# Edge attention and the layers behind it in one program, with shared chain semaphores and the last softmax in column halves

### Which function is being tuned?

```python
def _L2_gnn_ref(H, W_lin, W_val, a, W_out, A0, src, dst):
    Xq = (H @ W_lin.T).reshape(bt, n, h, dh)          # queries, 4 heads of 64
    Xv = (H @ W_val.T).reshape(bt, n, h, dh)          # values
    e = jnp.einsum('behd,hd->beh', jax.nn.leaky_relu(Xq[:, src] + Xq[:, dst], 0.2), a)
    e = e + jnp.log(A0[src, dst] + EPS)[None, :, None]
    e_t = e.transpose(1, 0, 2)
    m = jax.ops.segment_max(e_t, src, num_segments=n)
    ex = jnp.exp(e_t - m[src])
    attn = ex / jax.ops.segment_sum(ex, src, num_segments=n)[src]
    Y = segment_sum(attn[..., None] * Vt, src, num_segments=n)   # Vt = Xv[:, dst]
    return Y.reshape(bt, n, d) @ W_out.T

def _L3_gnn_ref(features, A, W1, b1, W2, b2):
    _, U = jnp.linalg.eigh(L_norm)                    # of the 64x64 Laplacian
    agg = jnp.einsum('mn,bnd->bmd', U.T, features)
    out = jax.nn.relu(agg @ W1 + b1) @ W2 + b2
    return jnp.einsum('nm,bmd->bnd', U, out)
```

### What was edited?

The edge stage and the last stage become one block, each engine running the first's instructions and then the second's. The block of the first layers ends without GpSimd's drain, and after it the semaphores are cleared without a barrier of all engines. Each engine's chain of dependent instructions (VectorE's, GpSimd's) now counts on one semaphore through the whole kernel. VectorE builds the first two splits of queries before it copies the last group of values. In the last quarter, reciprocal, product, transposes and both splits of the weights go by column halves. The loads and clears of the last stage wait for the last dot products; ScalarE converts its weights between the last exponential and the last `attn_hi`; VectorE makes the first two pairs before the last `attn_lo`.

```diff
-class Seq:
+class Chain:
+    def __init__(self, sem):
+        self.sem, self.n = sem, 0
+class Seq:
-    def __init__(self, eng, sem):
-        self.eng, self.sem, self.n = eng, sem, 0
+    def __init__(self, eng, chain):
+        self.eng, self.chain, self.sem = eng, chain, chain.sem
     def add(self, instruction):
         instruction.then_inc(self.sem, 1)
-        self.n = self.n + 1
+        self.chain.n = self.chain.n + 1
...
# first_layers, VectorE, end
+            dve.wait_ge(qd, 2)
+            queries_ready(dve)
             values(LAST)
# edge_attention
-        stack = ...
         leaky = low.leaky + [sb(f"leaky{i}", [P, C, E]) for i in range(len(low.leaky), RING)]
+        stack = ...
...
# ScalarE, end
                 exponent(QUARTS - 1)
-                weights_hi(QUARTS - 1)
+            weights_ready(act)
+            for n, part in enumerate(COLUMN_HALVES):
+                weights_hi(QUARTS - 1, n, part)
...
+        def queries_ready(dve):
+            build(dve, 0)
+            build(dve, 1)
...
# VectorE, end
                 total(QUARTS - 1)
-                inverse(QUARTS - 1, 0)
-                inverse(QUARTS - 1, 1)
-                weights(QUARTS - 1)
-                weights_lo(QUARTS - 1)
-                dve.wait_ge(low, QUARTS)
+            for n in range(2):
+                inverse(QUARTS - 1, n)
+                weights(QUARTS - 1, slice(n * E // 2, (n + 1) * E // 2))
+            pairs_ready(dve)
+            for n, part in enumerate(COLUMN_HALVES):
+                weights_lo(QUARTS - 1, n, part)
...
# TensorE, end
-                turn(QUARTS - 1)
+            turn(QUARTS - 1, 0, range(EC // 2))
+            turn(QUARTS - 1, 1, range(EC // 2, EC))
# attention_and_spectral, SyncE
+            sp.wait_ge(scored["dotted"], B // 4)
                 sp.dma_start(wo_raw, ...).then_inc(w_in, 16)
# GpSimd
+            pool.wait_ge(scored["dotted"], B // 4)
                 p.memset(b1r[:, :], 0.0).then_inc(cleared, 1)
...
+            pool.wait_ge(scored["low"], QUARTS + 1)
                 low(w[1][:, :, :], wo_raw, w[0][:, :, :])
...
+        def pairs_ready(dve):
+            dve.sem_inc(summed, DEPTH)
+            build(dve, 0)
+            build(dve, 1)
# TensorE
+            pe.wait_ge(scored["high"], QUARTS + 1)
+            pe.wait_ge(scored["low"], QUARTS + 1)
                 for i in range(PRODUCTS):
...
# network
-    def stage(function, *args):
-        ...
-        result = function(nc, sem, *args)
-        nc.clear_and_free_semaphores(own)
-        nc.all_engine_barrier()
-        return result
...
+                with nc.Block(no_gpsimd_drain=True) as block:
+                    ...                       # layers[0..4]; VectorE gets queries_ready
+                nc.clear_and_free_semaphores(of_layers)
...
+                with nc.Block() as block:
+                    @block.sync
+                    def _(sp):
+                        edges[0](sp)
+                        last[0](sp)
+                    ...                       # the same for the other engines
+                nc.clear_and_free_semaphores(of_edges + of_last)
+                nc.all_engine_barrier()
```

More of the change, by code:

```diff
@@ L105, in step @@
     def step(self, v, dve, s, i):
-        n, sem = s.n, s.sem
+        n, sem = s.chain.n, s.sem
         at = slice(i + 1, i + 2)
@@ L114, in step @@
         dve.wait_ge(sem, n + 3)
-        s.n = n + 3
+        s.chain.n = n + 3
     def tail(self, v, s):
@@ L228, in back_update @@
                                          ALU.mult, ALU.add))
-        s.eng.wait_ge(s.sem, s.n)
+        s.wait()
         for h in range(h0, 2):
@@ L263, in rows_of_tridiagonal @@
             s.add(v.tensor_copy(rows[n * q:(n + 1) * q, 0:2, :], rows[0:q, 0:2, :]))
-        dve.wait_ge(s.sem, s.n)
+        s.wait()
 class Laplacian:
@@ L1227, in edge_attention @@
         ac, apad = sb("acol", [P, C]), low.apad
+        leaky = low.leaky + [sb(f"leaky{i}", [P, C, E]) for i in range(len(low.leaky), RING)]
         stack = [[sb(f"stack{i}{n}", [P, TWO, D], F32R) for n in range(2)] for i in range(STACKS)]
-        leaky = low.leaky + [sb(f"leaky{i}", [P, C, E]) for i in range(len(low.leaky), RING)]
         ps_g = [ctx.enter_context(nc.psum_tensor(f"sc_g{i}", [P, C, E], F32)) for i in range(GATHERS)]
@@ L1232, in edge_attention @@
         ev.place(xq[0:N, 6 * E:8 * E])
-        ev_chain, ev_pool, squares, norms = (sem("ev_" + n) for n in ("chain", "pool_chain", "squares", "norms"))
+        squares, norms = (sem("ev_" + n) for n in ("squares", "norms"))
         EV_AT = {8: 0, 11: 1, 15: 2, 16: 3, 19: 4, 23: 5, 24: 6, 27: 7}
         score, top, tops, ex, run, tot = (xq[:, n * E:(n + 1) * E] for n in range(6))
-        load, zero, placed, stacked, gathered, leaked, dotted, work, diff, exped, weighed, turned, high, low = (
-            sem("sc_" + n) for n in ("load", "zero", "placed", "stack", "gathered", "leaky", "dot", "softmax_chain", "less_maximum",
+        load, zero, placed, stacked, gathered, leaked, dotted, diff, exped, weighed, turned, high, low = (
+            sem("sc_" + n) for n in ("load", "zero", "placed", "stack", "gathered", "leaky", "dot", "less_maximum",
@@ new lines, in edge_attention, with on_sync, on_gpsimd, on_scalar @@
+        COLUMN_HALVES = (slice(0, EC // 2), slice(EC // 2, EC))
+        def on_sync(sp):
+            sp.dma_start(ac[:, :], acol).then_inc(load, 16)
+        def on_gpsimd(pool):
+            pool.memset(apad[:, :, :], 0.0).then_inc(zero, 1)
+            ev.inverse_norm(nc.gpsimd, Seq(pool, c["pool_chain"]), squares).then_inc(norms, 1)
+        def on_scalar(act, weights_ready):
+            a = nc.scalar
+            def weights_hi(q, n=0, part=slice(0, EC)):
+                act.wait_ge(turned, q + n + 1)
+                a.activation(attn[0][:, part, q * P:(q + 1) * P], ps_s[(q + n) % 2][:, :].rearrange("p (k e) -> p k e", k=EC)[:, part],
+                             ACT.Copy).then_inc(high, 1)
+            def exponent(q):
+                act.wait_ge(diff, q + 1)
+                a.activation(ex, top, ACT.Exp).then_inc(exped, 1)
+            for b in range(B):
+                act.wait_ge(gathered, b + 1)
+                if b >= RING:
+                    act.wait_ge(dotted, (b - RING) // 4 + 1)
+                a.activation(leaky[b % RING][:, :, :], ps_g[b % GATHERS][:, :, :], ACT.Prelu, alpha=SLOPE).then_inc(leaked, 1)
+                q, at = b // PER_Q - 1, b % PER_Q
+                if q >= 0 and at == 12:
+                    exponent(q)
+                if q >= 0 and at == PER_Q - 1:
+                    weights_hi(q)
+            exponent(QUARTS - 1)
+            weights_ready(act)
+            for n, part in enumerate(COLUMN_HALVES):
+                weights_hi(QUARTS - 1, n, part)
@@ new lines, in queries_ready, with on_vector, maximum, total @@
+        def queries_ready(dve):
+            build(dve, 0)
+            build(dve, 1)
+        def on_vector(dve, pairs_ready):
+            v = nc.vector
+            s = Seq(dve, c["vector_chain"])
+            def maximum(q):
+                dve.wait_ge(dotted, (q + 1) * SLOTS)
+                s.after(v.tensor_tensor(score, ps_s[q % 2][:, :], m["log_adj"][:, :], ALU.add))
+                s.after(v.tensor_tensor_scan(top, m["drop_start"][:, :], score, -BIG, ALU.add, ALU.max))
+                s.after(v.tensor_tensor_scan(tops[:, ::-1], m["drop_last"][:, ::-1], top[:, ::-1], -BIG, ALU.add, ALU.max))
+                v.tensor_tensor(top, score, tops, ALU.subtract).then_inc(diff, 1)
+            def total(q):
+                dve.wait_ge(exped, q + 1)
+                s.after(v.tensor_tensor_scan(run, m["keep_start"][:, :], ex, 0.0, ALU.mult, ALU.add))
+                s.after(v.scalar_tensor_tensor(tops, run, -1.0 / BIG, m["drop_last"][:, :], ALU.mult, ALU.mult))
+                s.after(v.tensor_tensor_scan(tot[:, ::-1], m["keep_last"][:, ::-1], tops[:, ::-1], 0.0, ALU.mult, ALU.add))
+            def inverse(q, part):
+                h = slice(part * E // 2, (part + 1) * E // 2)
+                s.after(v.reciprocal(run[:, h], tot[:, h]))
+            def weights(q, part=slice(0, E)):
+                v.tensor_tensor(tops[:, part], ex[:, part], run[:, part], ALU.mult).then_inc(weighed, 1)
+            def weights_lo(q, n=0, part=slice(0, EC)):
+                dve.wait_ge(high, q + n + 1)
+                hi, lo = (z[:, part, q * P:(q + 1) * P] for z in attn)
+                v.tensor_tensor(lo, ps_s[(q + n) % 2][:, :].rearrange("p (k e) -> p k e", k=EC)[:, part], hi.bitcast(F32),
+                                ALU.subtract).then_inc(low, 1)
+            dve.wait_ge(load, 16)
+            dve.wait_ge(zero, 1)
+            for k in range(C):
+                for half in range(2):
+                    h = slice(half * DH, (half + 1) * DH)
+                    o = 2 * k + half
```

(206 more changed lines are left out.)

677 lines of the change are left out of this document (224 added, 453 removed).

### What did one profiled run look like?

One profiled execution on the slowest core, in us unless ns is written; L12 is line 12 of the kernel. 1 busy time (PEld: TensorE's weight loads), 2 busy tenths in 40 slices (PEclk: granted clock), 3 DMA queues, 4 the chain that ended last, 5 costly groups with the idle time before them and its releaser, 6 DMA issues. The chain is left out here.

```text
span 1994.4 us, 32224 instructions
## 1 busy us (share of the span) xinstructions
PE 1899.6 (95%) x11545; PEld 1606.7 (81%) x11545; DVE 1511.0 (76%) x3963; ACT 1150.1 (58%) x1791; POOL 653.2 (33%) x1672
## 2 busy tenths in 40 slices
PE   7999999999999999999999999999799899699996
PEld 7888888888899999988877778867699344579895
DVE  7888875666666677888888889868565688889575
ACT  5555555455455454544444367667575788457675
POOL 2444431323224342000000066466442000108775
PEclk9999999999999999999999999999799999899898
DMA  3111001001000000010000053122221000014022
GB/s 119 33 32 65 1 1 43 1 1 43 1 1 1 1 1 1 1 43 0 1 1 0 1 173 108 43 64 91 69 75 54 1 1 1 11 38 133 14 75 85
DMA packets 61534, 71.13 MB, mean 36 GB/s; under 512 B 3767, under 2 KB 55102, under 8 KB 61374
## 3 DMA queue, kind: packets, MB, share of 16 engines
q1 hardware_dynamic: 61374, 69.07, 10.8%
HBM read 43.90 MB, written 25.17 MB: 35 GB/s over the span
## 5 line engine op out<-in xcount | busy, mean ns | idle before, releaser
L2041 ACT ACTIVATE l_gates<-l_acc,l_b 128x512 f32<-128x512 f32 (+1 forms) x408 | 240.0, 620 | 84.4 <-PE l_acc L475 82.5
L473 PE MATMUL l_acc<-l_x_hi,l_w1x_hi 128*128 128x336 f32 (+1 forms) x544 | 187.0, 344 | 1.0 <-ACT l_gates L2041 0.8
L475 PE MATMUL l_acc<-l_x_lo,l_w1x_hi 128*128 128x336 f32 (+1 forms) x544 | 187.6, 345 | 0.0
L474 PE MATMUL l_acc<-l_x_hi,l_w1x_lo 128*128 128x336 f32 (+1 forms) x544 | 187.4, 344 | 0.0
L473 PE MATMUL l_acc<-l_x_hi,l_w0x_hi 128*128 128x512 f32 x464 | 181.6, 391 | 3.3 <-ACT l_gates L2041 3.3
L1930 ACT ACTIVATE l_x_hi<-hT 128x512 fp32r<-128x512 f32 (+1 forms) x112 | 82.4, 786 | 174.4 <-PE l_acc L475 174.4
L474 PE MATMUL l_acc<-l_x_hi,l_w0x_lo 128*128 128x512 f32 x464 | 180.8, 390 | 0.0
L475 PE MATMUL l_acc<-l_x_lo,l_w0x_hi 128*128 128x512 f32 x464 | 180.7, 389 | 0.0
L2051 ACT ACTIVATE l_gates<-l_cell 128x512 f32<-128x512 f32 (+1 forms) x112 | 63.7, 569 | 168.8 <-DVE l_cell L2102 139.1
L244 POOL TENSOR_TENSOR bi_shifted<-bi_shifted 32x126 f32<-32x126 f32 (+61 forms) x62 | 18.0, 290 | 420.0 <-DVE bi_shifted L231 420.0
L1266 ACT ACTIVATE leaky<-sc_g 128x1024 f32<-128x1024 f32 x128 | 121.1, 1031 | 21.8 <-PE sc_g L1380 21.4
(11 more groups left out here) (525 smaller groups left out, 6154.1 us busy)
## 6 DMA issues: line engine op xcount, KB each, us to landing
xin<-in_x_t SPq DMA_DIRECT2D x16, 512.0 KB, 3.7
hidB<-in_x SPq DMA_DIRECT2D x16, 512.0 KB, 4.8
x<-hT SPq DMA_DIRECT2D x16, 512.0 KB, 3.2
hidB<-x SPq DMA_DIRECT2D x16, 512.0 KB, 3.9
x<-hidB SPq DMA_DIRECT2D x16, 512.0 KB, 2.9
attention_residual<-x SPq DMA_DIRECT2D x16, 512.0 KB, 3.9
out_x<-hT SPq DMA_DIRECT2D x16, 512.0 KB, 2.9
l_rawx<-in_wih SPq DMA_DIRECT2D x4, 1024.0 KB, 5.3
```

Of the source, the lines that this page charges most:

```text
L473: t.matmul(out, left[0], right[0], start=start, stop=False)
L474: t.matmul(out, left[1], right[0], start=False, stop=False)
L475: return t.matmul(out, left[0], right[1], start=False, stop=stop)
L2041: i = a.activation(gates[:, j, q, 0:n], acc[:, j, q, 0:n], FUNC[q], bias=b[:, o:o + 1])
```

### How long did it take before?

| | before |
|---|---|
| time, median of 3 | 2000.64 us (1998.8 to 2001.52) |
| time of the profiled execution | 1996.19 us |
| its span | 1994.4 us |
| PE busy | 1899.6 us (95%) |
| DVE busy | 1511.0 us (76%) |
| ACT busy | 1150.1 us (58%) |
| POOL busy | 653.2 us (33%) |
| first gather of the edge stage on PE | 1552.77 us |
| first attention product on PE | 1712.99 us |

### What was predicted before the run?

The prediction took the kernel to be bound by chains at the two seams, with nothing else running beside them. Its terms 3.4 + 2.2 + 0.5 = 6.1 us gave 1994.5 us, range 1991 to 1998 us.

### Did it help?

The kernel needs nearly the same time, 0.34% less.

| | before | after |
|---|---|---|
| time, median of 6 | 2000.66 us (1997.19 to 2001.52) | 1992.54 us (1990.38 to 1994.70) |
| ratio after to before | | 0.9966, 95% interval 0.9956 to 0.9975 |
| time of the profiled execution | 1996.19 us | 1994.70 us |
| its span | 1994.4 us | 1992.9 us |
| end of the last projection to first gather, PE | 5.79 us | 1.67 us |

The ratio is 6.8 us of 2000.66 (5.0 to 8.8). The two profiled executions differ by 1.5 us only: the one of after is the longest of its six, the one of before is shorter than all but one of the executions of that kernel timed here. So the trace is used for the lengths of pieces, and the timed executions for the whole.

A forecast was written before the change was run, and what follows sets the result against it.

The forecast's parts named there:

- First seam: Last projection to first gather: both query-splitting builds fit into VectorE's 6.12 us wait, first gather starts 3.4 us earlier.
- The mis-sized term: End of the block before the edge stage: 0.9 to 1.3 us of its 1.80 us stays.
- Paced by ScalarE: Edge stage: ScalarE's leaky relus, 128 of 1.03 us, set the pace, so the whole stage moves by 3.4 us.
- Second seam: Last softmax's first reciprocal to first product: about 6.5 us instead of 8.70, 2.2 us gained.
- perhaps 0.5 us more: First products of the last stage: ScalarE's and GpSimd's conversions no longer lie beside them, gaining perhaps 0.5 us.
- Sharing the chains' semaphores costs nothing: Whole kernel: waiting for an in-order engine's newest instruction is the same wait on a shared semaphore, so no cost.
- the feared loss beside the LSTM: LSTM stage: shared-chain waits or code placement delay small VectorE instructions, 10 us or more, 2006 us; chance of slower 0.05.

### Why was the prediction right, and which terms were off?

**Main cause of the measured outcome.** The kernel got 6.8 us faster (ratio 0.9966, 0.9956 to 0.9975) because TensorE waits less at two seams between stages, where it has no other work: 4.12 us less between the last projection and the first gather of the edge stage (5.79 to 1.67 us), and 2.40 us less between the last softmax's first reciprocal and the first product (8.70 to 6.30 us). With both seams put back and the shared semaphores kept, the kernel took 2000.51 us against 2000.04 for the one before (ratio 1.0001, 0.9993 to 1.0010): the seams are the whole gain, to within 2 us. With the first alone put back the ratio was 0.9985, with the second alone 0.9978. The 6.8 us go by the ratio; the medians are 8.1 us apart.

**First seam: mechanism right, size too small.** The forecast was that splitting the queries of the first graphs would fit into VectorE's 6.12 us of waiting, that the end of the block would keep 0.9 to 1.3 us, and that 3.4 us would be gained. TensorE's pause shortened by 4.12 us. The builds fitted (VectorE still had 1.54 us of wait left). The mis-sized term is the end of the block: without GpSimd's drain and the barrier it kept 0.40 us. With only the builds put back, TensorE's pause was 4.35 us; with drain and barrier back too, 5.71 us; in the changed kernel it is 1.67. So 2.68 us of the seam were VectorE's work and 1.36 us synchronization. By its start alone the first gather seems to meet the forecast of 3.4 us (1552.77 to 1549.42, 3.35 us earlier), but that is chance: in the later of these two traces the last projection ended 0.77 us later.

**A part that the forecast left out: the clock behind the pause.** From the end of the last projection to the first leaky relu it was 7.04 us before and 2.41 us after, 4.63 us less, 0.5 us more than TensorE's pause shortened. Windows of the pause and of the 5 us behind it show why (columns: stretch; its length; busy time and instructions of PE, PE's weight loads, DVE, ACT, POOL; granted clock; DMA share; GB/s). Before the change:

```profile
1547.00:1552.70 5.70, 0.00 (x0) 0.00 (x0) 3.78 (x5) 1.02 (x1) 0.53 (x1) 0.80 0.01 0
1552.70:1558.00 5.30, 5.23 (x13) 3.70 (x14) 4.91 (x13) 3.98 (x5) 0.00 (x0) 0.57 0.01 2
```

After the change:

```profile
1547.80:1549.40 1.60, 0.00 (x0) 0.01 (x1) 1.22 (x1) 1.01 (x1) 0.00 (x0) 1.00 0.00 0
1549.40:1554.40 5.00, 4.22 (x14) 2.23 (x14) 3.05 (x9) 4.24 (x5) 0.53 (x1) 1.00 0.02 2
```

TensorE was idle for 5.79 us and worked on at a mean of 0.57 of its 2.4 GHz, which is mostly the 1.2 GHz level; after an idle time of 1.67 us it stayed at 2.4 GHz. With only the builds put back (4.35 us idle) the 5 us behind the pause had 0.66. The first two gathers of 512 columns let ScalarE start 0.74 us behind their start instead of 1.25. That goes with the clock in every trace: 0.73 or 0.74 us in the four with the short pause, 1.22 to 1.26 us in the four with a longer one.

**Paced by ScalarE: right.** The forecast said that the edge stage moves as a whole since the leaky relus set its pace. First relu to first reciprocal took 150.24 to 150.29 us in the kernel before, in the changed one and in the four timed kernels with one or both seams, or only the builds, put back.

**Second seam: right.** The forecast was 6.5 us from the first reciprocal to the first product, 2.2 us gained; it was 6.30, 2.40 gained. Undoing the column halves alone made it 6.90 us, putting the first two pairs behind the low parts 6.76 us. Undoing all of it, with the block's end and a barrier, made it 8.69 us. The two parts undone alone account for 0.60 and 0.46 of the 2.40 us; what is left, the end of the block and the barrier with what stood behind them, was not undone alone. As forecast, ScalarE's conversions, moved ahead of the last high part, held up nothing there.

**The step that failed: "perhaps 0.5 us more" from products that start undisturbed.** The forecast was that moving the weights' conversions away would make the 32 products shorter, ScalarE's and GpSimd's alike. ScalarE's did leave them. GpSimd's subtractions did not: they started at 1706.81 us, 0.06 us behind the first product. VectorE's pairs beside them took 1.16 and 1.02 us before; in the changed kernel the only pair built beside them took 0.67. But from the first product to the first matmul behind the products it was 65.82 us before and 66.34 after. What this length goes with is how soon the clock rises: the first matmul at full clock came 4.77 us behind the first product before and 5.99 us after. Over the eight kernels with either order:

| kernel | first product to first full-clock matmul | products, us |
|---|---|---|
| second seam undone | 3.56 | 65.34 |
| first seam undone | 4.29 | 65.56 |
| before | 4.77 | 65.82 |
| both seams undone | 4.78 | 65.83 |
| first pairs behind the low parts | 5.18 | 66.03 |
| column halves undone | 5.65 | 66.24 |
| after | 5.99 | 66.34 |
| only the builds put back | 6.11 | 66.52 |

The order of the conversions doesn't stand out against this. The new order gave 65.56 us at 4.29 and 66.03 at 5.18, so by interpolation 65.81 at 4.77, where the old order gave 65.82. So the term of 0.5 us measured near nought; no run moved the conversions or the clock alone, and the profiled changed kernel even spent 0.5 us more there. The errors cancel in part: 3.4 + 2.2 + 0.5 = 6.1 us forecast, 4.63 + 2.40 = 7.03 us at the seams in the trace, 6.8 us (5.0 to 8.8) timed. That the forecast of 1994.5 us stands near the measured 1992.54 owes something to this: the first seam was put 1.2 us too small, and the products' 0.5 us did not come.

**Sharing the chains' semaphores costs nothing: right,** and the feared loss beside the LSTM did not come. That is the kernel with both seams put back, ratio 1.0001 (0.9993 to 1.0010).

**Where the traces alone mislead.** The spans of the two profiles differ by 1.5 us only, though the lead at the first product is 6.24 us (1712.99 to 1706.75; 7.03 us from the two seams, less the 0.77 us by which the last projection ended later). It is 5.72 us at the end of the products and 2.85 us at the second group of the attention's matmuls (1787.19 to 1784.34), since TensorE, at a pause of some 3 us in the attention, kept the clock in the one execution and lost it in the other. The rest, down to 1.5 us, goes behind that place. Before the change, the stretch from the first attention matmul on:

```profile
1778.81:1784.00 5.19, 2.06 (x125) 1.93 (x128) 1.23 (x1) 1.02 (x1) 0.00 (x0) 1.00 0.55 189
1784.00:1790.00 6.00, 6.00 (x117) 5.74 (x112) 3.90 (x7) 2.05 (x2) 0.00 (x0) 1.00 0.05 10
```

After the change:

```profile
1773.09:1778.30 5.21, 1.93 (x116) 1.79 (x117) 1.23 (x1) 1.02 (x1) 0.00 (x0) 0.92 0.56 193
1778.30:1784.00 5.70, 5.70 (x37) 5.58 (x37) 1.23 (x1) 1.03 (x1) 0.00 (x0) 0.50 0.01 3
```

The same matmuls are issued, but the second stretch is all at 1.2 GHz in the later trace. From the first group of the attention to the second it took 8.38 us before and 11.25 us after. The change leaves the instructions there as they were. That the other executions of the changed kernel went better at this place is inferred from their times and clocks (five of six at a mean of 0.981 or more, against 0.979 in the profiled one), not seen.

### What carries over to other kernels?

Look for the stretch at the end of each stage in which an engine waits for the last result, and put the next stage's first preparation there: here that was 2.68 us, and dropping the drain and the barrier another 1.36. When a whole chain is alone on the path, split its tensors so that the next engine's work lies beside it, and fill what wait is left with work that is needed next (0.60 and 0.46 us here, each from one trace). Price a seam with what TensorE does behind it too, and judge a gain of a few us by many executions and by the lengths of pieces, not by the difference of two spans.

### What did the runs show of the hardware?

- TensorE's clock behind a pause. Behind 1.66 to 1.67 us of idling it was granted in full (four traces), behind 4.35 us the next 5 us had a mean of 0.66, behind 5.71 us of 0.50 and 0.55 (two kernels), behind 5.79 us of 0.55. Pauses of about 3 us in one place of the program, between two groups of the attention's matmuls, went either way, and their length doesn't order them: over the next 3 us the clock was 1.00 behind 3.10, 3.13 and 3.40 us, 0.50 behind 3.01, 3.28 and 3.37 us, and 0.73 to 0.74 behind 3.12 and 3.55 us. Where it fell to 0.50 in the changed kernel (3.28 us), the next group came 2.9 us later than in the kernel before, where it held (3.13 us). The Trainium skill, TensorE: Matmul & The Clock Gate, section "What's actually happening", says that the number of matmuls at the low clock changes from run to run of the same kernel. The runs agree as far as they go: over whole executions, 32 of the kernel before had mean granted clocks of 0.977 to 0.982. Over kernels that issue the same products, the rise came 3.56 to 6.11 us behind the first of them.
- VectorE beside GpSimd. A pair, a product of two tensors in SBUF of 128x512, takes 0.69 us alone. Beside GpSimd's first subtraction of one SBUF tensor from another, one pair took 1.76 us (first pairs behind the low parts) and one 1.83 us (second seam undone). In the changed kernel it was the other way round: the pair kept its 0.67 us and the subtraction took 2.04 us, against 1.29 us before. The Trainium skill, SBUF — State Buffer, section "SBUF: two separate sides", says that a VectorE operation with two SBUF inputs and a GpSimd operation that reads SBUF lock each other out of a shared port. The lengthened rows agree with that; no run here separates the lock from another cause. None of this shows in the length of the 32 products: the kernel with the pair of 1.83 us had the shortest, 65.34 us.
- The end of a block without GpSimd's drain and without the barrier behind it kept VectorE for 0.40 us, with both 1.66 to 1.80 us.
